# Cross-attention and routed experts on one core: a new order of all engines between the last batch steps and the first expert tiles

## The edit

Between step 6 and the first pair every engine gets a new order. Batch 6's choice, weights and slot rows move on VectorE into iterations 0 to 2 of the pair loop, batch 7's from iterations 2 to 5 to 5 to 8, and the second plan from 6, 7, 9 to 8, 9, 12. Batch 6's scatters on GpSimd move behind those of pairs 0 and 1; batch 7's stay behind pair 4. More expert splits stand behind the last MLP rows: from index 5 in place of 10 on VectorE. In step 6 the statistics of batch 5's rows move ahead of two query steps, and batch 4's weights behind them. `attend(7)` waits for its two halves separately. Two blocks of 30 and 40 transposes whose result nobody reads stand around the first tile transposes. Batch 6's MLP result and batch 7's second query transposes get other PSUM banks.

```diff
         def queries_bank(b, t, j):
-            return bk(2 + j) if b == 0 and t == 1 else ring[j]
+            return bk(2 + j) if b in (0, NB - 1) and t == 1 else ring[j]
+        def y_ring(b):
+            return ring[0] if b == NB - 2 else ring[3]
...
             def attend(b):
-                pe.wait_ge(qnT_split, 4 * b + 4)
                 for t in range(TT):
-                    if t and live(b - 2) and b < NB - 1:
+                    pe.wait_ge(qnT_split, 4 * b + 4 if b < NB - 1 else 4 * b + 2 * t + 2)
+                    if t and live(b - 2):
                         logits(b - 2)
...
+            def keep_busy(n):
+                for _ in range(n):
+                    pe.transpose(bk(2)[:, 0:P], ident[:], ident[:])
...
+            mlp_up(6, 2)
             last_transposes(5)
-            mlp_up(6, 2)
-            logits(5)
+            attend(7)
             mlp_up(6, 3)
-            attend(7)
-            positions(5)
             mlp_down(6, 0)
             middle_transposes(7)
             mlp_down(6, 1)
+            positions(5)
...
-            plan_rows(0)
             logits(6)
             mlp_down(7, 0)
+            plan_rows(0)
             mlp_down(7, 1)
-            positions(6)
+            keep_busy(30)
             tile_transposes(0)
             tile_transposes(1)
+            keep_busy(40)
             for k in range(PAIRS + 2):
...
-                if k == 0:
+                if k == 1:
+                    positions(6)
+                if k == 3:
                     last_transposes(7)
-                if k == 1:
+                if k == 4:
                     logits(7)
-                if k == 4:
+                if k == 7:
                     positions(7)
-                if k == 8:
+                if k == 11:
                     plan_rows(1)
...
# VectorE, step(b)
+                if b == NB - 2:
+                    rows_stats(b - 1)
                 queries_norm(b + 1, 1)
                 queries_lo(b + 1, 0)
-                if live(b - 2):
+                if live(b - 2) and b < NB - 2:
                     combine_weights(b - 2)
-                if live(b - 1):
+                if live(b - 1) and b < NB - 2:
                     rows_stats(b - 1)
...
# VectorE, behind step 6
-            group_scores(6)
-            group_mask(6)
-            choose(6)
-            combine_weights(6)
             rows_out(7)
             rows_stats(7)
-            slot_rows(6)
-            for n in range(10, 14):
+            for n in range(5, 14):
                 expert_low(n)
...
# VectorE, pair loop
+                if k == 0:
+                    group_scores(6)
+                    group_mask(6)
+                    choose(6)
+                if k == 1:
+                    combine_weights(6)
                 if k == 2:
+                    slot_rows(6)
+                    expert_low(14)
+                if k == 5:
                     group_scores(7)
                     group_mask(7)
-                    expert_low(14)
-                if k == 3:
+                if k == 6:
                     choose(7)
-                if k == 4:
+                if k == 7:
                     combine_weights(7)
-                if k == 5:
+                    expert_low(15)
+                if k == 8:
                     slot_rows(7)
-                    expert_low(15)
-                if k == 6:
                     plan_counts(1)
-                if k == 7:
+                if k == 9:
                     plan_tiles(1)
-                if k == 9:
+                if k == 12:
                     plan_tables(1)
...
# GpSimd
-            scatter(4)
+            scatter(4, range(6))
             attended_scales(7)
-            scatter(5, (0,))
+            scatter(4, range(6, 8))
             attended_rows(7)
+            scatter(5, range(2))
             rows_scales(6)
-            scatter(5, (1,))
+            scatter(5, range(2, 8))
             rows_scales(7)
+            for k in range(2):
+                y_scatter(k)
             scatter(6)
-            for k in range(5):
+            for k in range(2, 5):
                 y_scatter(k)
             scatter(7)
```

More of the change, by code:

```diff
@@ L743, in mlp_down @@
                     pe.wait_ge(W_split, 4 * (b + 2) + 2)
+                elif t == 0 and b == NB - 2:
+                    pe.wait_ge(qnT_split, 4 * NB)
                 elif t == 0:
@@ L749, in mlp_down @@
                     for m, (a, w) in enumerate(passes([u[:, c, t * P:(t + 1) * P] for u in h], [u[:, c, :] for u in w2_s])):
-                        last = pe.matmul(ring[3][:, t * D:(t + 1) * D], a, w, start=(c == 0 and m == 0),
+                        last = pe.matmul(y_ring(b)[:, t * D:(t + 1) * D], a, w, start=(c == 0 and m == 0),
                                          stop=(c == MC - 1 and m == 2))
@@ L1237, in _ @@
             gelus(6, 1)
+            queries_hi(7, 1)
             h_high(6, 0)
+            h_high(6, 1)
+            gelus(6, 2)
+            z_copy(5)
+            h_high(6, 2)
             expert_hi(0)
-            queries_hi(7, 1)
-            h_high(6, 1)
-            z_copy(5)
+            scores(5)
             expert_hi(1)
-            gelus(6, 2)
-            h_high(6, 2)
-            scores(5)
+            expert_hi(2)
             gelus(6, 3)
             h_high(6, 3)
-            for n in range(2, 6):
-                expert_hi(n)
+            expert_hi(3)
             mlp_in(7)
-            expert_hi(6)
-            expert_hi(7)
+            expert_hi(4)
+            expert_hi(5)
             gelus(7, 0)
             h_high(7, 0)
-            expert_hi(8)
+            expert_hi(6)
             gelus(7, 1)
             h_high(7, 1)
-            expert_hi(9)
+            expert_hi(7)
             gelus(7, 2)
@@ L1265, in _ @@
             scores(6)
-            for n in range(10, 14):
+            for n in range(8, 14):
                 expert_hi(n)
@@ L1433, in rows_out @@
                 dve.wait_ge(acc_x1, a + 1)
-                dve.tensor_tensor(acc[:, a, :], ring[3], acc[:, a, :], ALU.add).then_inc(x3_made, 1)
+                dve.tensor_tensor(acc[:, a, :], y_ring(a), acc[:, a, :], ALU.add).then_inc(x3_made, 1)
             def rows_stats(a):
@@ L1794, in add_choice @@
                 link(dve.tensor_tensor(a, fin[tb][j][:], a, ALU.add))
+            z_norm(5)
+            combine_weights(4)
             slot_rows(4)
+            queries_lo(7, 1)
             h_low(6, 0)
-            z_norm(5)
-            queries_lo(7, 1)
+            h_low(6, 1)
             expert_low(0)
-            h_low(6, 1)
-            expert_low(1)
-            h_low(6, 2)
             group_scores(5)
             group_mask(5)
-            choose(5)
-            h_low(6, 3)
-            combine_weights(5)
             attended(7)
             attended_variance(7)
-            slot_rows(5)
[L1812 to L1817, removed]
+            h_low(6, 2)
+            h_low(6, 3)
+            attended_norm(7)
+            choose(5)
+            combine_weights(5)
+            mlp_in_low(7)
+            slot_rows(5)
             rows_out(6)
             rows_stats(6)
-            plan_tiles(0)
[L1821 to L1825, removed]
-            plan_tables(0)
[L1827 to L1831, removed]
-            group_scores(6)
-            group_mask(6)
-            choose(6)
-            combine_weights(6)
+            expert_low(1)
+            h_low(7, 0)
+            expert_low(2)
+            z_norm(6)
+            h_low(7, 1)
+            plan_counts(0)
+            plan_tiles(0)
+            h_low(7, 2)
+            expert_low(3)
+            h_low(7, 3)
+            expert_low(4)
+            plan_tables(0)
             rows_out(7)
             rows_stats(7)
-            slot_rows(6)
-            for n in range(10, 14):
+            for n in range(5, 14):
                 expert_low(n)
@@ L2018, in _, with scatter @@
             biases(1)
-            def scatter(a, halves=range(TT)):
-                for t in halves:
-                    if t == 0:
+            def scatter(a, part_=range(TT * TOPK)):
+                for i in part_:
+                    if i == 0:
                         pool.wait_ge(filled[a % 2], 32 * (a // 2 + 1))
@@ L2026, in scatter @@
                         pool.wait_ge(row_made, a + 1)
-                    for j in range(TOPK):
-                        pool.indirect_dma_start(slots, bass.IndirectOffsetOnAxis(slot_row[:, a % 2, TOPK * t + j:TOPK * t + j + 1], 0),
-                                                zrow[:, a % 2, t, :], None).then_inc(scattered[a % 2], 16)
+                    pool.indirect_dma_start(slots, bass.IndirectOffsetOnAxis(slot_row[:, a % 2, i:i + 1], 0),
+                                            zrow[:, a % 2, i // TOPK, :], None).then_inc(scattered[a % 2], 16)
             def attended_scales(b):
@@ L2052, in step @@
                 if live(b - 3):
-                    scatter(b - 3, (0,))
```

(18 more changed lines are left out.)

## What the kernel has to compute

```python
# 1: attention without softmax, then an MLP
q, k, v = heads(LN(Q) @ wq), heads(LN(ctx) @ wk), heads(LN(ctx) @ wv)
out = einsum(einsum(l2norm(q), l2norm(k)), v)          # 16 heads of 64
x1 = Q + out @ wo + bo                                 # Q = layernorm(x)
x = x + x1 + gelu(LN(x1) @ w1 + b1) @ w2 + b2
# 2: mixture of experts on z = layernorm(x)
scores = sigmoid(z @ router.T);  sc = scores + e_bias
# 2 of 4 groups by their best two, then the 4 best experts of 16
tw = 2.5 * scores[tidx] / sum(scores[tidx])
routed = sum over the 4 of tw * (silu(z @ gate.T) * (z @ up.T)) @ down.T
x = x + routed + shared_mlp(z)
```

## Baseline

| | |
|---|---|
| median of 3 runs | 514.7 us (514.1 to 514.91) |
| profiled execution, its time | 510.02 us |
| its span | 508.2 us |
| TensorE busy | 468.2 us (92%) |
| VectorE busy | 374.3 us (74%) |
| ScalarE busy | 307.9 us (61%) |
| GpSimd busy | 297.8 us (59%) |
| mean granted TensorE clock | 0.975 |

### Its profile

How to read it: one execution, slowest core, us unless ns; L and a number is a source line. 1 busy time by engine, 2 the same in 40 slices (tenths; PEclk the granted TensorE clock), 3 DMA queues, 4 the chain that set the end, 5 groups by cost and what they waited for, 6 DMA issues and landing times.

```text
span 508.2 us, 10474 instructions
## 1 busy us (share of the span) xinstructions
PE 468.2 (92%) x3412; PEld 436.2 (86%) x3412; DVE 374.3 (74%) x875; ACT 307.9 (61%) x562; POOL 297.8 (59%) x309
## 2 busy tenths in 40 slices
PE   7899988699999997999999988859898999999996
PEld 6688878599989997999999988849898999999874
DVE  5836468667779797797996877985975677665497
ACT  4676855474745739257484574928666787786320
POOL 3857457734537876677675576444577777667000
PEclk9999999999999999899999988978999999999999
DMA  7242507999999997101101525456766666652794
GB/s 239 93 156 84 167 0 261 317 311 313 326 339 322 333 335 288 48 1 51 45 25 71 186 83 214 139 153 200 216 208 187 214 210 208 199 177 99 288 408 146
DMA packets 33896, 97.32 MB, mean 191 GB/s; under 512 B 5197, under 2 KB 22453, under 8 KB 33077
## 3 DMA queue, kind: packets, MB, share of 16 engines
q1 hardware_dynamic: 26373, 76.43, 46.6%
q0 software_dynamic: 6912, 19.93, 10.4%
q10 hardware_dynamic: 560, 0.30, 0.2%
HBM read 74.33 MB, written 60.06 MB: 264 GB/s over the span
## 4 chain that ended last, share of the span: by engine, by line
PE 54%; DVE 15%; POOL 8%; issue 7%; DMA 7%; ACT 7%; SPq 1%; DVEq 0%; POOLq 0%; ACTq 0%
PE bank L519 35%; PE bank L750 7%; POOL slots L2028 5%; DMA slots<-zrow,slot_row 5%; PE bank L588 4%; DVE acc L1794 3%; PE bank L563 2%; POOL choices L2048 2%; PE bank L814 2%; ACT hf L1107 2%; DMA zg<-slots 1%; PE bank L616 1%; DVE qnT_lo L395 1%; PE bank L850 1%; DVE qn L1417 1%
## 5 line engine op out<-in xcount | busy, mean ns | idle before, releaser
L2048 POOL DMA_INDIRECT choices<-ybuf,dest_tile x80 | 77.5, 969 | 35.1 <-issue 18.6
L2028 POOL DMA_INDIRECT slots<-zrow,slot_row x64 | 67.3, 1051 | 18.5 <-issue 18.2
L519 PE MATMUL bank<-ew,zTr_hi 128*128 x320 | 61.7, 291 | 2.6 <-DVE zTr_lo L395 2.5
L1931 POOL TENSOR_TENSOR rs_n<-rs_n,half 128x16 f32<-128x16 f32 (+1 forms) x21 | 61.8, 2941 | 1.8
L519 PEld LDWEIGHTS bank<-ew,zTr_hi 128*128 128x128 f32 x320 | 51.2, 196 | 3.5 <-issue 3.2
L519 PE MATMUL bank<-ew,zTr_lo 128*128 x160 | 46.0, 288 | 0.0
L519 PE MATMUL bank<-xnT_hi,w_hi 128*128 128x256 f32 x128 | 38.9, 304 | 0.4
L519 PE MATMUL bank<-W_hi,qnT_hi 128*128 128x256 f32 x128 | 37.9, 296 | 1.1 <-DVE qnT_lo L395 1.1
L750 PE MATMUL bank<-w_hi,h_hi 128*128 128x256 f32 x128 | 37.9, 296 | 0.6 <-DVE h_lo L395 0.5
L519 PE MATMUL bank<-xnT_lo,w_hi 128*128 128x256 f32 x128 | 37.3, 292 | 0.0
L519 PE MATMUL bank<-xnT_hi,w_lo 128*128 128x256 f32 x128 | 37.3, 291 | 0.0
(11 more groups left out here) (258 smaller groups left out, 1619.8 us busy)
## 6 DMA issues: line engine op xcount, KB each, us to landing
slots<-pad_block SPq DMA_DIRECT2D x16, 2304.0 KB, 23.1
zg<-slots SPq DMA_DIRECT2D x80, 144.0 KB
fin<-choices SPq DMA_DIRECT2D x16, 512.0 KB, 10.8
ew_raw<-in_experts SPq DMA_DIRECT2D x16, 384.0 KB, 4.7
qn<-in_L_xattn_w SPq DMA_DIRECT2D x4, 512.0 KB, 3.7
acc<-in_x SPq DMA_DIRECT2D x1, 1536.0 KB, 8.1
out<-acc SPq DMA_DIRECT2D x3, 512.0 KB, 2.9
choices<-ybuf,dest_tile POOLq DMA_INDIRECT x80
```

What stands on the lines that cost most here:

```text
L519: last = pe.matmul(out_, a, b, start=(n == 0 and m == 0), stop=(n == len(chunks) - 1 and m == 2))
L1931: return pool.tensor_tensor(dst, dst, half[0:dst.shape[0], 0:n], ALU.pow)
L2028: pool.indirect_dma_start(slots, bass.IndirectOffsetOnAxis(slot_row[:, a % 2, TOPK * t + j:TOPK * t + j + 1], 0), zrow[:, a % 2, t, :], No ...
L2048: pool.indirect_dma_start(choices, bass.IndirectOffsetOnAxis(dest_tile[:, k % 8, t:t + 1], 0), ybuf[y_slot(k)][:, t, :], None).then_inc(y_ ...
```

## On the chip

Change in run time: +1.1%.

The changed kernel takes 520.23 us (median of 4, 518.72 to 521.64) beside 514.4 us for the kernel before: a ratio of 1.0111, 95% interval 1.0077 to 1.0145, so 1.1% or 5.7 us slower. In a later series of ten runs, beside 511.5 us for the kernel before, it took 516.4 us, a ratio of 1.0093 (1.0052 to 1.0134). The profiled execution took 521.64 us, with a span of 519.8 us. It is the slowest of the four, and the profiled execution of the kernel before, 510.02 us, is faster than the four others of that kernel (513.64 to 514.91), so the two profiles lie further apart than the kernels do.

A forecast was written before the change was run, and what follows sets the result against it. TensorE, busy 92% of the span, was taken to bound the kernel, with VectorE and GpSimd pacing it around the change. 5.8 us gained, 4.7 given back and about 2 lost at half clock made plus 1: 515.7 us, range 509.5 to 520.5.

The forecast's parts named there:

- The mechanism: GpSimd's queue: batch 6's eight scatters now stand behind pair 1, and VectorE's step for pairs 12 and 13 waits for pair 5's.
- The first product was to come 5.8 us earlier, at 334.4: Before the first tile: VectorE, freed of batch 6's routing (some 5 us), lets TensorE's first expert product start 5.8 us earlier.
- the nine last splits: On VectorE behind the last MLP rows: nine expert splits stay ahead of the first tile, 0.90 us each, about 8 us.
- filling a wait: Before TensorE's first expert product: the dummy transposes fill its wait, so the half clock of 340 to 344 should go.
- The half clock behind the first product was to go: TensorE from 340 to 344: the clock of 0.50 should go, which helps the first pairs; no separate size given.
- VectorE was to go on at pair 12 49.1 us behind the first product: VectorE's wait for pair 5's second scatter: 49.1 us behind the first product against 44.4, giving back 4.7 of 5.8 us.
- Pair 1's scatter: Early pair loop: pair 1's result was counted 13.5 us behind the first product, as the start of 25 scatter intervals.
- The landing: Behind pair 5's second scatter: 4.1 us until VectorE can go on, added to 31.5 us for 25 scatter intervals.
- TensorE was to stand still for some 8 us and resume at half clock: Behind VectorE's wait for pair 5's scatters: TensorE stops some 8 us in one piece; the half clock costs about 2 us.
- The sum: Whole kernel: 1.1 us gained up to VectorE's wait, about 2 us lost to the half clock behind it: plus 1.

The follow-up runs named there:

- second profile of the changed kernel: The changed kernel, nothing altered, run again on the chip of the run with both batches' routing put back: 516.4 us, 1.0093 of the kernel before.

## Looking back

### Why the prediction was right

The forecast was 515.7 us, 1.0 above the kernel before, with a range of 509.5 to 520.5 and a chance of 0.42 for slower; the kernel took 520.23, 5.7 above and 0.3 us inside the upper edge of the range. The mechanism was the right one: scatters moved to a later place in GpSimd's queue, which VectorE then waits for. Three terms of the sum were too kind, and a second delay was not in it; that the time still lay within the range owes something to its width. Times "behind step 6" are counted, in each profile, from VectorE's addition of an MLP result right behind step 6 of the first part (286.77 us in the profile before, 289.75 in the one after).

**The main cause.** GpSimd sends one scatter every 1.27 us and takes everything in program order. The change put batch 6's eight scatters behind those of pairs 0 and 1, from ahead of a time when GpSimd was free (in the kernel before it stood idle for 5.07 us ahead of pair 0's result, and for 1.23 and 2.44 us ahead of two later ones) into one when it never pauses. The eight take 10.2 us there; the later pauses absorb some, and pair 5's second scatter came 35.3 us behind pair 0's first in place of 27.4. VectorE's step for pairs 12 and 13 needs pair 5's scatters landed, and that came 103.4 us behind step 6 in place of 97.8. The proof is that edit made alone in the kernel before: it took 519.81 us beside 510.4, 8.8 us more by the ratio, with a wait of VectorE of 8.78 us in place of 2.74, although the first product stood where it had stood. The whole change costs 5.7 us; so the rest of it may be worth some 3 us, though the two intervals overlap. With the routing of both batches put back and the rest of the change kept, the kernel took 0.9949 of the one before, which points the same way.

**A second delay, which the prediction did not price.** Batch 7's rows are made three iterations later. With batch 6 put back in front of the first tile on all engines, the kernel stayed at 1.0078 of the one before: GpSimd had finished pair 4 at 364.7 and stood idle for 7.26 us until VectorE had batch 7's rows. With batch 7's routing put back as well the ratio fell to 0.9949 (0.9904 to 0.9995), beside 1.0093 for the changed kernel on the same chip. In the changed kernel itself the longer queue hides this delay: the rows were there 2.2 us before GpSimd came to them.

**The first product was to come 5.8 us earlier, at 334.4: mis-sized.** It came 52.4 us behind step 6 in place of 53.4, 1.0 us earlier (3.0 in a second profile of the changed kernel). VectorE did come to the nine last splits 6.9 us earlier behind step 6 (the last MLP rows were added at 329.79, and at 333.67 before, with step 6 ending 3.0 us later); but it now has nine splits there, 7.88 us, where it had four, 3.59. The prediction counted them and put their start 3 us too early: a stop of TensorE of 1.97 us for batch 6's rows and a clock of 0.59 from 318 to 322 were not in the count, and are the likely reason. Then the forty dummy transposes held TensorE: the first tile's low half was ready at about 339.9 and the first product started at 342.15. They had been taken as filling a wait. Without the dummies the first product came 2.7 us earlier (0.7 against the second profile of the changed kernel), but at a clock of 0.50, and the time did not move: 1.0126, beside 1.0111 and 1.0093.

**The half clock behind the first product was to go, which helps the first pairs: the clock right, the help lost.** The window from 342 to 346 ran at 1.00, where 340 to 344 had 0.50 before. Yet pair 0's first scatter came 13.1 us behind the first product, 12.9 before. VectorE chose batch 6's experts from 345.55 to 348.8, between two pairs; TensorE stood still for 2.54 us until it had the choice and then ran at 0.64 from 350 to 354. Where batch 6 is routed ahead of the first tile again, with the dummies kept, pair 0's scatter came 8.2 us behind the first product, and 10.3 us with both batches put back.

**VectorE was to go on at pair 12 49.1 us behind the first product: right within 2 us.** It was 51.0 (342.15 to 393.16), and 50.2 in the second profile. Pair 1's scatter began 15.9 us behind the first product, not 13.5, for the reason just given. The landing took 2.6 us from the start of the last scatter (390.54 to 393.16) and not 4.1. GpSimd's row shows 0.96 us for each of them; the Trainium skill, Perfetto Trace Analysis, section "DMA Instruction — SWDGE (GPSIMD)", says that the end shown there is that of making the descriptors and not of moving the data. The trace agrees: what waited for the data went on 1.66 us behind the end of the row.

**TensorE was to stand still for some 8 us and resume at half clock, about 2 us more: right in kind, too long.** It was VectorE that waited 7.92 us; TensorE stood still for 5.50 us in one piece, and the clock then was 0.50 and 0.67 for two windows of 4 us. Busy time times the missing share, 3.21 x 0.50 + 3.83 x 0.33, gives an estimate of 2.9 us lost. From the end of the wait to the end of the span it took 126.6 us, and 123.7 before.

**The sum.** Predicted were 1.1 us gained at the wait and 2 lost behind it, plus 1. Measured in the two profiles behind step 6: the wait ends 5.7 us later, and 2.9 us are lost behind it, 8.6 in all; the median of the runs has 5.7. At the wait the sum was off by 6.8 us: 4.8 are the first product's 5.8 us that became 1.0, and 1.9 the way from there to the wait. In the second profile of the changed kernel the wait ends 2.8 us later than before: 2.8 us are then missing at the first product and 1.1 on the way.

**What was not the cause.** The wait itself could be removed without removing the loss. With a ring of 16 pairs for the scatter targets, so that pair 12 waits for nobody, the kernel was still at 1.0063 (1.0032 to 1.0094). GpSimd sent its last scatter at 477.58, 187.8 us behind step 6 where the kernel before has 182.9, and TensorE waited 2.16 us for the closing loads. How much of the gain over 1.0111 and 1.0093 is real, the intervals do not say.

### What to carry to other kernels

An in-order queue that is at its limit in one stage is charged in items and not in engine shares: count the items between two points that others wait for, and look where the queue last stood idle. GpSimd was busy for 59% of the span, and eight items of 1.27 us, moved from ahead of its last long pause to behind it, cost 8.8 us. Work that feeds such a queue costs in the same way when it comes too late: the queue stood idle for 7.26 us in front of rows made three iterations later, as soon as it was no longer behind. A wait that disappears with a longer ring proves little: the backlog came back at the closing loads.

### What had not been expected of the hardware

With the dummy transposes the clock was 1.00 behind the first product (342 to 346), without them 0.50 (339 to 343). It did not last: one stop of 2.54 us later it was at 0.64. The length of a stop alone did not tell the clock behind it: in the kernel before, 1.84 us ahead of 311.30 were followed by 0.60 from 312 to 316, and with batch 6 put back in front 2.12 us ahead of the first product were followed by 1.00. The same kernel varied more between executions than the effects of single terms: the changed kernel took 512.2 to 519.6 us in ten runs on one chip, and its first product stood 52.4 us behind step 6 in one profile and 50.4 in another.
